# Edge sort in a graph layer: one-hot slots that overlap, and zero rows written by stores of their own

### What does this kernel compute?

```python
sums = segment_sum(edge_attr, src, n)
counts = segment_sum(ones(100000), src, n)
edge_attr_agg = sums / maximum(counts, 1.0)[:, None]
combined = concatenate([x, edge_attr_agg, u[batch]], axis=1)   # batch is all zero
h = relu(combined @ W1 + b1)
out = layernorm(x + (h @ W2 + b2))
```

### Which lines change?

`perm` shrinks from 4 x 128 to 3 x 114 + 128 = 470 columns per tile: slot r begins at column 114 r, and TensorE still loads 128 columns from there, so that rows 114 to 127 of slots 0 to 2 now hold edges of the next slot instead of zeros. Those rows all go to the trash rows of `sorted_rows`. The zero rows are written by 26 indirect stores of their own on GpSimd, one behind every sixth batch from batch 48 on, out of the zero tile `zero_rows`. The list `clear_d` and its four transfers are gone, GpSimd no longer waits for them at batch 24, and VectorE computes `zidx` after chunk 2 instead of after chunk 0.

```diff
-PLACES = SLOTS * P
+PLACES = (SLOTS - 1) * MOST_GROUPS + P
...
-            sp.wait_ge(s_idx, 3)
-            sp.dma_start(clear_d.rearrange("(p b) -> p b", p=P), zidx[:, :]).then_inc(s_clear_out, 16)
-            sp.wait_ge(s_clear_out, 16)
-            whole = (SPARE - 1) * CLEAR_BATCHES
-            sp.dma_start(idx[MOST_GROUPS:P - 1, SOON:BATCHES],
-                         clear_d[0:whole].rearrange("(p j) -> p j", p=SPARE - 1)).then_inc(s_clear_in, 16)
-            sp.dma_start(idx[P - 1:P, SOON:SOON + CLEAR_LAST], clear_d[whole:CLEARS * P].unsqueeze(0)
-                         ).then_inc(s_clear_in, 16)
-            sp.dma_start(idx[P - 1:P, SOON + CLEAR_LAST:BATCHES], trash_i[P - 1:P, SOON + CLEAR_LAST:BATCHES].bitcast(U32)
-                         ).then_inc(s_clear_in, 16)
...
+            sp.wait_ge(s_zero_tail, 16 * CLEARS)
             for s in range(CB):
                 sp.wait_ge(s_sent[s], 16 * CHUNKS)
...
-                nc.gpsimd.iota(place_of[:, r * P:(r + 1) * P], pattern=[[GROUP, P]], base=r - OWN,
+                at, end = r * MOST_GROUPS, (r + 1) * MOST_GROUPS if r < SLOTS - 1 else PLACES
+                nc.gpsimd.iota(place_of[:, at:end], pattern=[[GROUP, end - at]], base=r - OWN,
                                channel_multiplier=0).then_inc(s_const, 1)
...
+            zeroed = 0
             for n in range(BATCHES):
...
                 if n == SOON:
-                    pool.wait_ge(s_clear_in, 3 * 16)
-                    pool.wait_ge(s_idx, 4)
+                    pool.wait_ge(s_idx, 2)
                 if n == SOON + LOOK:
-                    pool.wait_ge(s_idx, 5)
+                    pool.wait_ge(s_idx, 3)
                 pool.wait_ge(s_pay, n + 1 + PSUM_FREE)
                 pool.indirect_dma_start(
                     out=sorted_rows, out_offset=bass.IndirectOffsetOnAxis(ap=idx[:, n:n + 1], axis=0),
                     in_=payload[s][:, :], in_offset=None).then_inc(s_sent[s], 16)
+                if n >= 2 * SOON and n % CB == 0 and zeroed < CLEARS:
+                    if zeroed == 0:
+                        pool.wait_ge(s_idx, 5)
+                    pool.indirect_dma_start(
+                        out=sorted_rows, out_offset=bass.IndirectOffsetOnAxis(ap=zidx[:, zeroed:zeroed + 1], axis=0),
+                        in_=zero_rows[:, :], in_offset=None).then_inc(s_zero_tail, 16)
+                    zeroed += 1
...
-                        places = perm[s][:, t, r * P:(r + 1) * P]
+                        places = perm[s][:, t, r * MOST_GROUPS:r * MOST_GROUPS + P]
...
-                rows = P if k == 0 else MOST_GROUPS
-                nc.vector.scalar_tensor_tensor(idx[0:rows, lo:hi], picked[0:rows, lo:hi], lane[0:rows, 0:1],
-                                               trash[0:rows, lo:hi], ALU.add, ALU.min).then_inc(s_idx, 1)
+                nc.vector.scalar_tensor_tensor(idx[:, lo:hi], picked[:, lo:hi], lane[:, 0:1], trash[:, lo:hi],
+                                               ALU.add, ALU.min).then_inc(s_idx, 1)
```

More of the change, by code:

```diff
@@ L63 @@
 SORT_ROWS = ZTRASH + CLEARS * P
-SPARE = P - MOST_GROUPS
 SUPER_COLS = -(-SUPERS // P)
-PLACES = SLOTS * P
+PLACES = (SLOTS - 1) * MOST_GROUPS + P
 OWN = 1024
@@ L73 @@
 MAGIC = 12582912.0
-CLEAR_BATCHES = BATCHES - SOON
-CLEAR_LAST = CLEARS * P - (SPARE - 1) * CLEAR_BATCHES
-assert 0 < CLEAR_LAST <= CLEAR_BATCHES
 FAR = 1.0e6
@@ L113, in build @@
     jump_d = nc.dram_tensor("jump_d", [BATCHES, E1], U16, kind="Internal").ap()
-    clear_d = nc.dram_tensor("clear_d", [CLEARS * P], U32, kind="Internal").ap()
     where_d = nc.dram_tensor("where_d", [2, SUPER_COLS * P], I32, kind="Internal").ap()
@@ L296, in build @@
         s_zero_super = sem("s_zero_super")
-        s_clear_out = sem("s_clear_out")
-        s_clear_in = sem("s_clear_in")
+        s_zero_tail = sem("s_zero_tail")
         s_w = sem("s_w")
@@ L549, in _ @@
                     in_=payload[s][:, :], in_offset=None).then_inc(s_sent[s], 16)
+                if n >= 2 * SOON and n % CB == 0 and zeroed < CLEARS:
[5 more added lines that the diff above has]
+                    zeroed += 1
+            assert zeroed == CLEARS
             pool.wait_ge(s_w2, 2 * 16)
@@ L1080, in _ @@
             chunk(0, 0, 16, (0, 0, SOON))
+            chunk(1, 1, 16, (1, SOON, SOON + LOOK))
+            chunk(2, 2, 32, (2, SOON + LOOK, BATCHES))
             nc.vector.tensor_scalar(zrow[:, 0:BUCKETS], super_of[:, 1:E1], float(P), lane[:, 1:2], ALU.mult, ALU.add
@@ L1093, in _ @@
             dve.wait_ge(s_lookup, 4)
-            dve.wait_ge(s_idx, 2)
+            dve.wait_ge(s_idx, 4)
             nc.vector.tensor_tensor(zidx[:, :], zrow[:, :], ztrash[:, :], ALU.min).then_inc(s_idx, 1)
-            chunk(1, 1, 16, (1, SOON, SOON + LOOK))
-            chunk(2, 2, 32, (2, SOON + LOOK, BATCHES))
             nc.vector.tensor_tensor(passed[:, :, :],
```

### Where does the old version spend its time?

The page is one execution under the profiler, slowest core; times in us unless marked ns, Lnnn a source line. Parts: engine busy times, 40 slices in busy tenths (PEclk is TensorE's granted clock), DMA queues, the critical chain, the costliest instruction groups (busy, mean ns, idle before and its releaser), DMA issues.

```text
span 871.7 us, 32583 instructions
## 1 busy us (share of the span) xinstructions
PE 787.3 (90%) x11466; PEld 732.8 (84%) x11467; DVE 718.2 (82%) x2328; ACT 491.7 (56%) x998; POOL 412.8 (47%) x403
## 2 busy tenths in 40 slices
PE   5677999999999999999999579889888987999995
PEld 4366888999999999999999579889888986999995
DVE  8499987998998999899986188888888886577884
ACT  1134556656665666566567345555554552677775
POOL 3045666777777777777766120000010000778873
PEclk9789999999999999999999999999999998899998
DMA  8244687567767766776674399999997770011111
GB/s 196 80 143 126 184 179 220 188 199 216 199 193 202 218 193 193 212 210 187 196 214 146 115 290 278 273 289 280 280 279 221 225 230 11 25 49 60 48 61 60
DMA packets 169533, 156.17 MB, mean 179 GB/s; under 512 B 111428, under 2 KB 151493, under 8 KB 169370
## 3 DMA queue, kind: packets, MB, share of 16 engines
q1 hardware_dynamic: 152602, 102.20, 42.4%
q0 software_dynamic: 16896, 53.54, 18.6%
HBM read 95.34 MB, written 60.37 MB: 179 GB/s over the span
## 4 chain that ended last, share of the span: by engine, by line
PE 79%; DVE 10%; DMA 4%; issue 3%; ACT 1%; SPq 1%; DVEq 0%; ACTq 0%; POOL 0%; POOLq 0%
PE ps L794 29%; PE ps L849 22%; PE ps L726 9%; PE ps L901 8%; PE ps L885 5%; DVE onehot L1145 3%; DVE perm L1055 2%; PE ps L781 1%; PE ps L777 1%; DMA where_d<-where 1%; PE ps L717 1%; PE ps L743 1%; DVE pre L1039 1%; DVE picked L1042 1%; PE ps L775 1%
## 5 line engine op out<-in xcount | busy, mean ns | idle before, releaser
L547 POOL DMA_INDIRECT sorted_rows<-payload,idx x264 | 302.9, 1147 | 171.4 <-ACT payload L595 94.5
L794 PE MATMUL ps<-attr_buf,perm 128*128 128x198 bf16 x3168 | 310.6, 255 | 14.6 <-DVE perm L1055 13.4
L595 ACT CAST payload<-ps 128x792 bf16<-128x792 f32 x264 | 214.0, 832 | 182.6 <-PE ps L794 181.2
L794 PEld LDWEIGHTS ps<-attr_buf,perm 128*128 128x128 bf16 x3168 | 290.3, 97 | 29.3 <-DVE perm L1055 14.5
L1055 DVE TENSOR_SCALAR perm<-place_of,pos 128x512 bf16<-128x512 int16 x792 | 247.3, 370 | 19.1 <-PE ps L794 17.5
L1145 DVE TENSOR_SCALAR onehot<-node_of,sup 128x256 bf16<-128x256 int16 x903 | 197.0, 289 | 57.7 <-DMA sup<-sorted_rows 25.8
L849 PE MATMUL ps<-sup,onehot 128*128 128x65 bf16 x6192 | 201.8, 194 | 32.7 <-DVE onehot L1145 25.2
L849 PEld LDWEIGHTS ps<-sup,onehot 128*128 128x128 bf16 x6192 | 199.2, 98 | 35.4 <-issue 35.3
L651 ACT ACTIVATE apart<-node_of,sup 128x256 bf16<-128x256 int16 x129 | 65.5, 508 | 109.4 <-PE ps L849 104.3
L574 POOL TENSOR_TENSOR h_low<-pre,h_high 128x500 fp32r<-128x500 f32 x50 | 62.2, 1264 | 114.6 <-ACT pre L675 114.6
L726 PE MATMUL ps<-xt,w1x 128*128 128x125 f32 x800 | 100.3, 279 | 4.7 <-ACT xt L600 4.7
(11 more groups left out here) (143 smaller groups left out, 665.5 us busy)
## 6 DMA issues: line engine op xcount, KB each, us to landing
sup<-sorted_rows SPq DMA_DIRECT2D x129, 396.0 KB, 4.1
attr_buf<-in_edge_attr SPq DMA_DIRECT2D x43, 576.0 KB, 5.0
xs<-in_x SPq DMA_DIRECT2D x10, 560.0 KB
out<-z SPq DMA_DIRECT2D x25, 224.0 KB
x_stage<-in_x SPq DMA_DIRECT2D x47, 112.0 KB
sorted_rows<-payload,idx POOLq DMA_INDIRECT x264
pre<-jump_d SPq DMA_DIRECT2D x1, 1560.0 KB, 10.5
pre<-first_d SPq DMA_DIRECT2D x1, 780.0 KB, 7.2
```

Source lines behind the costliest of these rows:

```text
L547: pool.indirect_dma_start(out=sorted_rows, out_offset=bass.IndirectOffsetOnAxis(ap=idx[:, n:n + 1], axis=0), in_=payload[s][:, :], in_offs ...
L595: nc.scalar.copy(payload[s][:, :].rearrange("p (r w) -> p r w", w=PART), slots_p[s % PSUM_BUFS]).then_inc(s_pay, 1)
L794: last = nc.tensor.matmul(slot_p[s % PSUM_BUFS][r].rearrange("p (h f) -> p h f", f=PLANE), places, parts[:, :, s * BT + t, :, 1], start=(t ...
```

### How long did it take before?

| | |
|---|---|
| median of 3 runs | 873.43 us (871.93 to 873.71) |
| the profiled execution | 873.43 us, span 871.7 us |
| busy, share of the span | TensorE 90%, VectorE 82%, ScalarE 56%, GpSimd 47% |
| chain that ended last | PE 79%, DVE 10%, DMA 4%, issue 3% |
| in it, the sort's matmuls (L794) | 29% |
| indirect stores of the sort (L547) | 264, 302.9 us busy, 1147 ns each |
| writing perm (L1055) | 792, 247.3 us busy, 370 ns each |

### What was expected?

TensorE bounds the sort until added stores make GpSimd the limit: 15 us of delay, less what buffers hold, leaves about 9 us lost, less 1.5 gained; 873.4 + 7.5, rounded to 881 us, range 874 to 891.

### What happened to the run time?

The edit cost 0.72% of the run time.

The changed kernel takes 878.57 us (median of 6 runs, 876.77 to 881.32) against 872.69 us (6 runs of the kernel before beside it): a ratio of 1.0072, 95% interval 1.0052 to 1.009, so 5.9 us or 0.7% slower. Its profiled execution took 875.59 us, at the fast end of its runs, with a span of 873.6 us. Its further executions on record, 24 of them, took 875.37 to 882.49 us.

A forecast was written before the change was run, and what follows sets the result against it.

The forecast's parts named there:

- TensorE sets the pace of the sort and its work is not touched: Middle of the sort: TensorE busy 100.00 of 100 us, about 9.5 us per six-batch chunk, matmuls keeping their 128x198 shape.
- 26 more stores on GpSimd make it the limit: Batches 48 to 198: one added indirect store per chunk makes GpSimd the limit for 26 chunks.
- Seven issues take 10.1 us per chunk, 0.6 us too much, 15 us in all: GpSimd in 26 chunks: seven issues of 1.44 us, gap included, take 10.1 us against TensorE's 9.5.
- The 1.144 us per issue: GpSimd's indirect stores: assumed length of one issue, with 0.30 us before the next, 1.44 us together.
- The payload and PSUM buffers absorb 4 to 6 us of it: Six payload and three PSUM buffers let GpSimd fall 4 to 6 us behind before ScalarE, then TensorE, stop.
- The step that failed: First chunks, VectorE busy 19.41 of 20 us: comparison of 470 columns, with zero-row operations moved out, gains 1 to 2 us.
- 881 us: Whole kernel: forecast time, 873.4 + 7.5 rounded, range 874 to 891; slower had chance 0.77.

### Why was the prediction right in the total and wrong in a step?

The main cause: the 26 zero-row stores make GpSimd's issue rate the limit of the sort, and GpSimd's issues are the longer because VectorE's comparisons are 470 and not 512 columns wide. The stores with perm left at 512 columns and its slots 128 apart cost nothing that can be told from noise, and neither does the narrower perm where the stores are spaced more widely; together they cost 5.9 us. The changed kernel's chunks of six batches took 9.92 us while the stores ran, against TensorE's 9.57. With the same 26 stores one per eight batches instead of six the loss vanished (873.06 us, ratio 0.9996); one per three batches it grew to 888.01 us; and with 26 stores one per six batches but comparisons of 512 columns it shrank to 874.53 us.

- TensorE sets the pace of the sort and its work is not touched: right. It was busy 100.00 of 100 us in the middle of the sort before, and its matmuls kept 253 ns with the overlapping slots.
- 26 more stores on GpSimd make it the limit: right. TensorE fell to 98.0 and 98.5 of 100 us, ScalarE began to wait for stores to land (17.9 us from 140 to 400 us), and the spacing alone moved the time from 873 to 888 us. The extra bytes had no part: the kernel with the wider spacing wrote as many.
- Seven issues take 10.1 us per chunk, 0.6 us too much, 15 us in all: too large. 9.92 us was measured, 0.35 us over, 8.8 us in 25 chunks (7.6 us if measured between batches 60 and 204). The 1.144 us per issue came from a kernel in which GpSimd waited between issues. There an issue that met three comparisons of VectorE took 1.21 us on average; back to back, in the changed kernel, it took 1.12 us, and the mean of all payload issues was 1.10 us.
- The payload and PSUM buffers absorb 4 to 6 us of it: too large as well. Against the kernel before, GpSimd was 7.4 us late at batch 204, just behind the last zero-row store, and 4.6 us late at the last one, so 2.8 us came back. With one store per three batches the kernel took 15.0 us more than with one per eight, where its pace over 12.5 chunks would make 18.6, so about 3.6 us were absorbed. With comparisons of 512 columns, GpSimd was 3.0 us late at batch 204 and 0.6 us at the last, and TensorE stayed busy 100.00 of 100 us: the whole delay fitted into the buffers.
- The step that failed: the narrower comparison was to give back 1 to 2 us in the first chunks, where VectorE is the limit, and to matter nowhere else. Where the stores come one per eight batches it gives back nothing that the medians show (873.06 us with 470 columns and 872.77 with 512); a lead of about 1 us at the first zero-row store is all that the traces have of it. And it costs 4 to 5 us once GpSimd is full. On one chip, with the changed kernel's stores and slots and each tile of perm at its old address, comparisons of 470 columns took 880.25 us and of 512 columns 875.52. Between the changed kernel, 878.57 us, and the same stores with perm put back to 512 columns, 874.53 us, lie 4.0 us (as ratios to the kernel before, 1.0072 and 1.0013, which is 5.1 us). With perm put back like that the stores alone cost only 1.2 us (interval -0.8 to 3.1), not 9.
- So 881 us came near 878.57 by luck, because two errors cancelled: the stores alone were priced too high and the narrower comparison had the wrong sign.

The Trainium skill, page "SBUF — State Buffer", section "Who interferes with whom", says that VectorE's `tensor_scalar` in a two-port mode and GpSimd share one pair of ports, which the one that starts first holds for its whole instruction. The page "DMA: Bandwidth & Descriptors", section "SWDGE vs HWDGE vs iDMA", adds that GpSimd writes its DMA descriptors into SBUF, and that VectorE in such a mode locks it out of that. By these rules an issue that meets comparisons gets longer, if the comparisons run in such a mode, which no run here shows. The lengths in the trace of the changed kernel agree: 0.96 us beside at most one comparison, 1.12 us on average beside three, 1.55 us beside six.

What stays open: that issues come out shorter with comparisons only 8 ns longer (medians of 344 and 336 ns, in the kernel before and the changed one) is measured; that the phase of the two engines makes them so is a reading of the traces, and no run shifted the phase by itself. Slots 114 instead of 128 columns apart may add up to 1.7 us (875.52 us, ratio 1.0032, against 874.53, ratio 1.0013, both with 512 columns); the intervals do not tell that from nothing. And the changed kernel was not timed beside the experiments, so it is compared with them by ratios; the pair 880.25 and 875.52 us does not need that.

### What carries over to other kernels?

Count an engine's room by issues, with the fixed gap between them: GpSimd here looked 73% busy before the change and had 0.9 us free per chunk (9.57 less six times 1.144 and 0.30), and one more indirect store took 1.27 us and its 0.30. Work that must be added to such an engine is spread until it fits; one store per eight batches instead of six cost nothing. What buffers can hold is free as well (2.4 to 3.6 us in these kernels), and only the delay beyond it reaches the engine that sets the pace, so a small slowdown of the limit can turn no loss into one of several us. A saving on an engine that shares something with the new limit is to be tried by itself, as it can turn into a cost.

### What was not expected of the hardware?

Shortening VectorE's comparison from 512 to 470 columns lengthened GpSimd's indirect issues, from 1079 to 1101 ns with the tiles of perm at the same addresses, and from 1062 to 1097 ns where slots and tiles move closer too (all from 140 to 400 us), with 4.7 and 4.0 us of kernel time. With one zero-row store per eight batches they went from 1089 to 1136 ns at no cost in time. What grows is the number of issues over 1.4 us: from 7 to 17, from 1 to 20 and from 6 to 22. With 470 columns most of them run beside six comparisons.
